# Interleaving a subspace rotation with the next layer's first q and k rows, and moving a head load between two pairs of stores

### What is the reference?

```python
# L0: x += gate * attention(modulated layernorm(x)); x += gate * mixture of 4 experts, top 2
# L1: rotation in a 64-wide subspace
U, _ = qr(P)                       # (288, 64)
R = expm(A(cond))                  # (batch, 64, 64), A skew
z = einsum('btn,nd->btd', x, U)
x = x + einsum('btd,nd->btn', z @ R - z, U)
# L2: attention with normalised heads
xn = _ln(x) * (1 + sc_msa) + sh_msa
q, k, v = split(xn @ w_qkv + b_qkv)      # 16 heads of 18
q, k = _ln(q, g_q), _ln(k, g_k)          # per head: needs a variance and its inverse root
o = softmax(q k^T / sqrt(18)) v
x = x + g_msa * (o @ w_proj + b_proj)
x = x + g_mlp * mlp(modulated layernorm(x))
# L3: like L2, without the head normalisation
```

### What does the change do?

Batch 0 is rotated as soon as its two products are there, and its moments are taken at once. The products of its q and k rows then alternate with the rotation of batches 1 to 3, which moves to other PSUM banks (two of the four score banks for the sums, the other two for the transposes and for z) so that the two side banks are free. Batch 1's moments and normalisation go among batch 0's q and k rows, and the inverse of batch 0's root goes after the second of the four value tiles. GpSimd takes batch 1's root behind the first of batch 0's four squares. In all three attention layers SyncE loads group 0's heads after the stores of chunks 0 and 1, ahead of those of chunks 2 and 3.

```diff
-        banks3 = [psT, psM[:, 0, :], psM[:, 1, :]]
+        def rotation_banks(b):
+            return [psS[:, 3, :] if b else psT, psM[:, 0, :], psM[:, 1, :]]
+        def subspace_bank(b):
+            return psS[:, 2, :] if b else psO
...
                 store_pair(n0, 0)
+                load_heads(l, 0)
                 store_pair(n0, 2)
-                load_heads(l, 0)
...
# GpSimd, attention(1)
-                    pool.wait_ge(rt_add.sem, rt_add.at(B, 0))
+                    pool.wait_ge(rt_add.sem, rt_add.at(1, 0))
...
                         square(l, 0, t)
-                    root(l, "T1", 1)
+                        if t == 0:
+                            root(l, "T1", 1)
...
# ScalarE, the rotation's copies
             for b in range(B):
+                if b == 3:
+                    rows_modulated(1, "T1", 0)
...
# VectorE, attention(1)
                     for t in range(TB):
-                        keep_qk(l, 0, t)
-                        if t:
-                            sum_squares(0, t - 1)
-                    sum_squares(0, TB - 1)
-                    variance(0)
-                    for t in range(TB):
                         keep_values(l, 0, t)
-                    normed_rows(l, 1)
-                    inverse_deviation(0)
+                        if t == 1:
+                            inverse_deviation(0)
...
# VectorE, the rotation
+                into_subspace(0)
+                rotated(0)
+                dve.wait_ge(rt_add.sem, rt_add.at(1, 0))
+                moments(1, "T1", 0)
+                into_subspace(1)
+                for t in range(TB):
+                    normalise(1, "T1", 0, t)
+                rotated(1)
+                keep_qk(1, 0, 0)
+                into_subspace(2)
+                keep_qk(1, 0, 1)
+                rotated(2)
+                moments(1, "T1", 1)
+                sum_squares(0, 0)
+                keep_qk(1, 0, 2)
+                into_subspace(3)
+                sum_squares(0, 1)
+                for t in range(TB):
+                    normalise(1, "T1", 1, t)
+                keep_qk(1, 0, 3)
+                rotated(3)
+                sum_squares(0, 2)
+                sum_squares(0, 3)
+                variance(0)
...
# TensorE, the rotation
                 rows(0)
                 rows(1)
-                for b in range(B):
-                    into_subspace(b)
-                    if b + 2 < B:
-                        rows(b + 2)
-                    rotated(b)
+                into_subspace(0)
+                rotated(0)
+                into_subspace(1)
+                rows(2)
+                pe.wait_ge(s_attw[1], 48)
+                pe.wait_ge(s_center, CENTER_STEPS)
+                for c in range(NC3):
+                    rows_transposed(1, "T1", 0, c)
+                rotated(1)
+                for t in range(TB):
+                    project_q(1, 0, t)
+                    project_k(1, 0, t)
+                    if t == 0:
+                        into_subspace(2)
+                        rows(3)
+                    elif t == 1:
+                        rotated(2)
+                    elif t == 2:
+                        into_subspace(3)
+                rotated(3)
```

More of the change, by code:

```diff
@@ L1016, in attention @@
                 after(act, f2_mm.sem, f2_mm.at(ITER0[l], 0))
-                if l < 2:
+                if l == 0:
                     rows_modulated(l, "T1", 0)
@@ L1066, in _ @@
             for b in range(B):
+                if b == 3:
+                    rows_modulated(1, "T1", 0)
                 for c in range(NC3):
                     act.wait_ge(rt_T.sem, rt_T.at(b, c + 1))
-                    nc.scalar.activation(h2T[0:CH, c, b * N:(b + 1) * N], banks3[c][0:CH, :], ACT.Copy).then_inc(rt_h.sem, 1)
+                    nc.scalar.activation(h2T[0:CH, c, b * N:(b + 1) * N], rotation_banks(b)[c][0:CH, :], ACT.Copy).then_inc(rt_h.sem, 1)
             attention(1)
@@ L1639, in rotation, with into_subspace, rotated @@
                 step(v.tensor_copy(w_rot, psS[0:D, :, 0:C]))
-                for b in range(B):
+                def into_subspace(b):
                     dve.wait_ge(rt_z.sem, rt_z.at(b, 1))
-                    v.tensor_copy(zT[:, b % 2, :], psO[0:D, :]).then_inc(rt_zc.sem, 1)
+                    v.tensor_copy(zT[:, b % 2, :], subspace_bank(b)[0:D, :]).then_inc(rt_zc.sem, 1)
+                def rotated(b):
                     for t in range(TB):
@@ L1645, in rotation @@
                         dve.wait_ge(rt_mm.sem, rt_mm.at(b, t + 1))
[L1646 to L1653, removed]
+                        v.tensor_tensor(xt, psS[:, t % 2, 0:C], xt, ALU.add).then_inc(rt_add.sem, 1)
+                into_subspace(0)
[22 more added lines that the diff above has]
+                variance(0)
                 dve.wait_ge(rt_add.sem, rt_add.at(B, 0))
@@ L2051, in attention @@
                 pe.wait_ge(s_attw[l], 48)
[L2052 to L2056, removed]
-                    pe.wait_ge(x2_ready.sem, x2_ready.at(ITER0[2], 0))
[L2058 to L2062, removed]
+                if l == 2:
+                    pe.wait_ge(x2_ready.sem, x2_ready.at(ITER0[2], 0))
+                if l == 0:
                     for c in range(NC3):
@@ L2065, in attention @@
                 if l == 1:
-                    for t in range(TB):
-                        project_q(l, 0, t)
-                        project_k(l, 0, t)
                     for t in range(TB):
@@ L2074, in attention @@
                         heads_transposed(l, 0, c)
+                    pe.wait_ge(rt_h.sem, rt_h.at(B, 0))
+                    pe.wait_ge(rt_zc.sem, rt_zc.at(B, 0))
+                    pe.wait_ge(rt_add.sem, rt_add.at(B, 0))
                     for t in range(TB):
@@ L2298, in rows @@
                             pe.wait_ge(rt_h.sem, rt_h.at(b - 1, c + 1))
+                        if b == 1 and c == 0:
+                            ready(LIN_STEPS + 1)
                         for t in range(TB):
-                            last = nc.tensor.transpose(banks3[c][0:CH, t * P:(t + 1) * P], x[:, b * TB + t, c * CH:(c + 1) * CH], eye[:, :])
+                            last = nc.tensor.transpose(rotation_banks(b)[c][0:CH, t * P:(t + 1) * P], x[:, b * TB + t, c * CH:(c + 1) * CH], eye[:, :])
                         last.then_inc(rt_T.sem, 1)
@@ L2306, in into_subspace @@
                     for c in range(NC3):
-                        last = mmul(psO[0:D, :], u_c[:, c, :], h2T[0:CH, c, b * N:(b + 1) * N], start=(c == 0), stop=(c == NC3 - 1))
+                        last = mmul(subspace_bank(b)[0:D, :], u_c[:, c, :], h2T[0:CH, c, b * N:(b + 1) * N], start=(c == 0), stop=(c == NC3 - 1))
                     last.then_inc(rt_z.sem, 1)
@@ L2311, in rotated @@
                     pe.wait_ge(rt_zc.sem, rt_zc.at(b, 1))
-                    if b == 0:
-                        ready(LIN_STEPS + 1)
                     for t in range(TB):
-                        pe.wait_ge(rt_add.sem, rt_add.at(b, t - 3))
-                        mmul(psS[:, t, 0:C], zT[:, b % 2, t * P:(t + 1) * P], w_rot[:, b, :], start=True, stop=True).then_inc(rt_mm.sem, 1)
+                        pe.wait_ge(rt_add.sem, rt_add.at(b, t - 1))
+                        mmul(psS[:, t % 2, 0:C], zT[:, b % 2, t * P:(t + 1) * P], w_rot[:, b, :], start=True, stop=True).then_inc(rt_mm.sem, 1)
                 rows(0)
                 rows(1)
-                for b in range(B):
-                    into_subspace(b)
-                    if b + 2 < B:
-                        rows(b + 2)
-                    rotated(b)
+                into_subspace(0)
[18 more added lines that the diff above has]
+                rotated(3)
             pe.wait_ge(s_eye, 1)
```

### Where does the old version spend its time?

One profiled execution on the slowest core, in us unless ns is written; L12 is line 12 of the kernel. 1 busy time (PEld: TensorE's weight loads), 2 busy tenths in 40 slices (PEclk: granted clock), 3 DMA queues, 4 the chain that ended last, 5 costly groups with the idle time before them and its releaser, 6 DMA issues.

```text
span 2244.2 us, 27224 instructions
## 1 busy us (share of the span) xinstructions
PE 2035.7 (91%) x9816; PEld 1000.5 (45%) x9816; DVE 1139.3 (51%) x3338; ACT 706.8 (31%) x1244; POOL 302.2 (13%) x385
## 2 busy tenths in 40 slices
PE   6889999999999999999966978788999899999999
PEld 2223343555555555665543323233555323333555
DVE  2666665226656665643236565565212576675201
ACT  1354555121011011101111444556121255556220
POOL 2112111100000000000032223211101022121100
PEclk9899999999999999999987999999999899999999
DMA  6244341301200100100012333331202035241000
GB/s 200 74 120 129 101 117 37 118 22 33 73 3 1 51 1 1 37 6 1 0 56 65 98 105 99 100 102 38 79 29 83 3 127 154 84 126 52 21 11 21
DMA packets 139108, 144.60 MB, mean 64 GB/s; under 512 B 22895, under 2 KB 125395, under 8 KB 137823
## 3 DMA queue, kind: packets, MB, share of 16 engines
q1 hardware_dynamic: 138255, 142.28, 21.5%
q10 hardware_dynamic: 720, 0.59, 0.1%
HBM read 96.43 MB, written 45.31 MB: 63 GB/s over the span
## 4 chain that ended last, share of the span: by engine, by line
PE 73%; DVE 9%; DMA 6%; issue 6%; ACT 2%; POOL 2%; SPq 1%; DVEq 0%; ACTq 0%; POOLq 0%
PE ps L2212 19%; PE ps L2179 16%; PE ps L1985 6%; PE ps L1961 5%; PE ps L1970 5%; PE ps L1995 4%; DVE mx L1141 4%; PE ps L2186 3%; PE ps L1903 3%; PE ps L1877 2%; DMA arena<-q_parts 2%; DMA q_parts<-arena 2%; DMA arena<-arena 2%; PE ps L1907 1%; PE ps L1855 1%
## 5 line engine op out<-in xcount | busy, mean ns | idle before, releaser
L1141 DVE TENSOR_REDUCE mx<-ps 128x1 f32<-128x512 f32 x768 | 502.9, 683 | 301.4 <-PE ps L1961 298.6
L984 ACT ACTIVATE arena<-ps 128x512 f32<-128x512 f32 x768 | 430.8, 600 | 457.1 <-PE ps L1970 454.6
L1961 PE MATMUL ps<-arena 108*128 108x512 bf16 x768 | 307.9, 404 | 58.5 <-DVE mx L1141 39.8
L1970 PE MATMUL ps<-arena 111*128 111x512 bf16 x768 | 297.7, 393 | 29.5 <-DMA arena<-arena 14.7
L2212 PE MATMUL ps<-w_a,arena 128*128 128x288 f32 x1152 | 287.0, 408 | 0.2 <-PE ps L1855 0.2
L2179 PE MATMUL ps<-h2T,w_a 128*128 128x512 f32 x576 | 267.4, 606 | 2.8 <-issue 2.3
L2212 PEld LDWEIGHTS ps<-w_a,arena 128*128 128x128 f32 x1152 | 216.4, 190 | 67.0 <-issue 9.5
L1985 PE MATMUL ps<-arena 128*32 128x512 f32 x1536 | 212.8, 627 | 2.1 <-ACT arena L984 2.1
L1054 ACT ACTIVATE arena<-ps,w_a 128x512 f32<-128x512 f32 x144 | 88.4, 688 | 373.1 <-PE ps L2186 373.0
L1970 PEld LDWEIGHTS ps<-arena 111*128 111x128 bf16 x768 | 74.5, 99 | 245.3 <-ACT arena L984 117.3
L1961 PEld LDWEIGHTS ps<-arena 108*128 108x128 bf16 x768 | 75.5, 99 | 207.3 <-DVE mx L1141 154.1
(11 more groups left out here) (215 smaller groups left out, 1914.2 us busy)
## 6 DMA issues: line engine op xcount, KB each, us to landing
arena<-k_parts SPq DMA_DIRECT2D x48, 432.0 KB
arena<-q_parts SPq DMA_DIRECT2D x48, 432.0 KB
arena<-inverse_sums SPq DMA_DIRECT2D x48, 256.0 KB
q_parts<-arena SPq DMA_DIRECT2D x24, 384.0 KB, 2.9
k_parts<-arena SPq DMA_DIRECT2D x24, 384.0 KB, 3.5
q_parts<-arena SPq DMA_DIRECT2D x24, 256.0 KB, 3.8
k_parts<-arena SPq DMA_DIRECT2D x24, 256.0 KB, 3.6
arena<-in_w_skew SPq DMA_DIRECT2D x8, 576.0 KB, 4.5
```

What stands on the lines that cost most here:

```text
L984: nc.scalar.activation(pT[:, step % 2, j * N:(j + 1) * N], ps[:, k % 3, :], ACT.Exp, scale=SCALE).then_inc(exp_done, 1)
L1141: v.tensor_reduce(m[:, t * G + j:t * G + j + 1], psM[:, k % 2, :], AX_X, ALU.max).then_inc(max_done, 1)
L1961: mmul(psM[:, k % 2, :], qT[n % RING][0:KM, j, t * P:(t + 1) * P], kT[n % RING][0:KM, j, :], start=True, stop=True).then_inc(max_mm, 1)
L1970: mmul(ps[:, k % 3, :], kT[n % RING][0:KS, j, kb * P:(kb + 1) * P], qT[n % RING][0:KS, j, :], start=True, stop=True).then_inc(s_mm, 1)
```

### How long did it take before?

| what | before |
|---|---|
| median of 3 runs | 2247.36 us (2247.03 to 2248.31) |
| the profiled execution's own time | 2245.96 us |
| its span in the profile | 2244.2 us |
| PE busy | 2035.7 us (91%) |
| DVE busy | 1139.3 us (51%) |
| ACT busy | 706.8 us (31%) |
| POOL busy | 302.2 us (13%) |
| share of the chain that ended last | PE 73%, DVE 9%, DMA 6%, issue 6%, ACT 2%, POOL 2% |

### Did it help?

Change in run time: -0.33%.

| | before | after |
|---|---|---|
| median | 2247.78 us (2243.84 to 2250.30, 8 runs) | 2239.90 us (2233.99 to 2245.58, 8 runs) |
| span of the profiled execution | 2244.2 us | 2232.2 us |

The ratio of after to before is 0.9967, with a 95% interval of 0.9952 to 0.9982: about 7.4 us faster, between 4.0 and 10.8. The size of the gain is thus less sure than either interval says.

What follows compares the result with a forecast made beforehand. TensorE's own order was taken as the bound, except in layer 0's opening and the passage into layer 1's attention. -10.8 + 3.5 + 2.0 = -5.3 us, about 1 us more from the clock, gave 2241.0 us, range 2233 to 2247.5.

Steps and rivals of the forecast that it cites:

- 8.8 us hole: Passage into layer 1's attention: VectorE's gap between batch 0's variance and the root's inverse; most of it was to go.
- the variance 2.7 us earlier: Rotation ahead of layer 1's attention: batch 0's variance was estimated about 2.7 us earlier.
- The clock was to gain about 1 us: TensorE: about 1 us more gained if its shorter pauses keep its clock up.
- The swapped load: Group 0's head load ahead of the next stores: later release costs 3.5 us in layer 0, about 2 us net in layer 1.
- Layer 2 didn't notice: Layer 2's attention: it prepares its heads early and should not notice the swapped load; no size given.
- not 1.8: Group 0's head load in layer 1's passage: issued about 1.8 us sooner than before, when pair 0's stores have landed.
- The total of 2241.0 us: Whole kernel: forecast time 2241.0 us, range 2233 to 2247.5, with chance 0.66 of being faster.
- The interleaving was put at 10.8 us: Passage into layer 1's attention: scaling of the heads starts near 1150.2 instead of 1161.02, about 10.8 us gained.

### Why the total was met, with two of its steps wrong

The main cause of the measured gain is the early inverse: the root's inverse of batch 0 no longer waits on VectorE behind all of the values and behind batch 1's moments and normalisation. With only that moved, the rotation and the load order left as before, the kernel took 9.9 us less (2235.72 us; ratio 0.9956, 0.9936 to 0.9975). In that trace the way from a fixed step of the rotation, VectorE's copy of w_rot, to the first exponent of layer 1's attention was 8.1 us shorter. Distances below count from that copy. The load ahead of the stores gives a part of the gain back: alone it cost 5.4 us (2253.01 us; ratio 1.0024, 1.0011 to 1.0036). The whole change was measured at 0.9967 and, a second time, at 0.9991.

- **Most of the 8.8 us hole between variance and inverse was to go.** Right. Before, the variance began at 1149.75 us and the inverse at 1158.76, 9.0 us later; with the change it is 3.0 us (1148.21 to 1151.25), and 0.9 us where only the inverse and batch 1's moments and normalisation were moved. There the scaling came 8.1 us earlier against the copy, and the first maximum 8.7 us. The 3.0 us that the change leaves are TensorE's: ahead of the inverse VectorE stood idle for 2.07 us until the values' product was there, which TensorE ran at half its clock (0.50 from 1144 to 1150 us).

- **Rotating batch 0 ahead was to bring the variance 2.7 us earlier.** This is the step that failed. Against the copy the variance came 2.3 us later in the changed kernel's first trace (51.95 us, 49.69 before), and 0.9 us later in its second trace and with the load order put back (50.54 us in both). TensorE's clock fell: in the stretch from 1105 to 1117 us the granted clock averaged 0.57 in the changed kernel (0.72 in its second trace), and 1.00 before at the same distance from the copy. Batch 1's z product, its projection into the subspace, took 5.38 us where the same six steps elsewhere take 2.79, behind a pause of 0.84 us for batch 0's z. In the first trace this product and three other groups of steps took 5.38, 2.80, 1.73 and 1.92 us, where the same steps take 2.79, 1.51, 1.06 and 1.24 elsewhere: 5.2 us more. By an estimate from these rows, if TensorE's order alone sets the variance, it would have stood near 46.7 us without that, 3.0 us earlier than before. By that estimate the overlap was worth what was forecast, and the lower clock took it.

- **The root's table load was not counted.** Before, ScalarE loaded the table from 1132.70 us on, long ahead of the root at 1150.01; with the change the load of 1.28 us stands between variance and root. It held nothing up in either trace of the changed kernel, as the root was done before VectorE had finished the values ahead of the inverse (1150.15 us in the first trace, with the inverse at 1151.25). The Trainium skill's page "ScalarE: Activation LUTs", section "What ACT_TABLE_LOAD costs", gives 1283 ns for the load, and the trace agrees with its 1.28 us; it adds a drain of 1380 ns for a full switch, which this trace doesn't show, as the root starts 1.30 us behind the load's start.

- **The clock was to gain about 1 us through shorter pauses.** Wrong for this stretch: from 1106 to 1116 us the granted clock was 0.50, the lower of its two levels, 1.2 GHz, where it had been at 2.4 before. Over the whole execution it averaged 0.963 in the profiled executions of both kernels. With the transposes of batch 2's rows put into the first pause, the z product took 2.79 us again; but TensorE then paused 4.61 us for the normalised rows, the granted clock was 0.53 from 1117 to 1131 us, and the variance came 4.6 us later than without that.

- **The swapped load was to hold up the next stores, for 3.5 us in layer 0 and 2.0 us in layer 1.** Right in its mechanism and its sum, but not in how it was split. The store behind the load kept ScalarE's last high part waiting: from its issue to the release it took 6.18 us in layer 1 with the change (1166.91 to 1173.09) and 3.25 us before (1172.58 to 1175.83). The Trainium skill's page "DMA: Bandwidth & Descriptors", section "Queues, rings and completion order", says that each DMA engine consumes its ring's descriptors in order, which the longer landing fits. The sum forecast was 5.5 us, and alone the swap cost 5.4 (2.5 to 8.1). In that kernel's own trace layer 1's first maximum came 3.6 us later and layer 0's 0.9 us; in layer 0 it was 3.5 us between two other traces whose openings ran at the same pace. Layer 2 didn't notice, as forecast (201.7 us from layer 1's last exponent to its first, 201.4 before). With the change the load was issued 1.8 us behind the last store it needs, about 3.3 us sooner than in the old order and not 1.8. This brought nothing, since TensorE's order puts a projection that waits for the stores ahead of the first maximum.

- **The total of 2241.0 us.** It was met (2239.90, and 2243.39 the second time) with some luck: the 2.7 us for the variance and the 1 us for the clock didn't come, and the two sets of runs of the changed kernel differ by nearly as much (3.5 us). The interleaving was put at 10.8 us; alone it gained 9.2 us in time (2237.52 us; ratio 0.9959, 0.9943 to 0.9975), but in its trace only 6.6 us up to the first maximum and 3.9 us up to the first exponent. The parts as measured add up to -9.2 + 5.4 = -3.8 us. What stays open is where the interleaving's gain beyond the passage comes from. The first pair of traces showed 7 us in layer 1's attention, but the same kernel took 351.3 us there in one execution and 362.3 us in another, so that is a difference between executions.

### What carries over to other kernels?

Before two stages are woven together, look for the one wait in between that a reordering on a single engine removes: here the moved inverse had the whole gain, and the elaborate overlap around it came with a slower clock, and the variance that it was to advance came later. A load that is moved ahead of stores isn't free when an engine's buffers wait for those stores: ask which instruction the consumer must run first, and whether that one hangs on what was pushed back. And price a part of a change from a fixed step nearby, not from the whole span, where executions of one program differ by more than the part.

### What did the runs show of the hardware that was not expected?

- One program's executions differ by much more than the first three of the kernel before suggested (2247.03 to 2248.31): it ran from 2238.82 to 2250.83 us over 22 runs. In the two traces of the changed kernel layer 1's attention took 351.3 and 362.3 us, with a granted clock of 0.95 and 0.94; TensorE was busy there for 5.2 us longer, and what the rest of the 11 us is was not separated.
- TensorE's granted clock averaged 0.57 in a stretch in which it was busy for 11.74 of 12 us by the profile, while with the rotation in its old order and only the inverse moved it held 1.00 at 11.95 of 12. Busy time as the profile counts it doesn't tell which of the two will come, as the busy time at half the clock is itself stretched.
